# Weight folding moved between two groups of zero products, and x stored by chunks, in an eight-core attention kernel

## The diff under test

The transposed x lies in DRAM as four pieces of 128 features by 512 keys, each piece contiguous, where it was one array of 128 rows of 2048. The host makes that layout. The three loads read from it: chunk 0, chunk 1, and chunks 2 and 3 together. On TensorE eight zero products stand ahead of the folds instead of sixteen, and four more behind the folds, ahead of the wait for chunk 0 of x. The four write bank `KEY_BANKS[1]`, which is 7.

```diff
-WARM_UP = 16
+WARM_UP, WARM_MORE = 8, 4
...
-                sp.dma_start(x_sb[:, chunk(0)], xT[:, chunk(0)]).then_inc(x_loaded[0], 16)
+                sp.dma_start(x_sb[:, chunk(0)], xT[0]).then_inc(x_loaded[0], 16)
                 sp.dma_start(sel_sb[QUICK_ROWS], sel[QUICK_ROWS]).then_inc(sel_loaded, 16)
-                sp.dma_start(x_sb[:, chunk(1)], xT[:, chunk(1)]).then_inc(x_loaded[1], 16)
-                sp.dma_start(x_sb[:, 2 * CH:], xT[:, 2 * CH:]).then_inc(x_loaded[2], 16)
+                sp.dma_start(x_sb[:, chunk(1)], xT[1]).then_inc(x_loaded[1], 16)
+                sp.dma_start(x_sb[:, 2 * CH:].rearrange("p (c s) -> p c s", s=CH),
+                             xT[2:NC].rearrange("c p s -> p c s")).then_inc(x_loaded[2], 16)
...
                 dots(0, 1, F_V, start=False).then_inc(dots_full, 1)
                 fold(Q_BANK, 0, F_V, P).then_inc(value_folded, 1)
 
+                for _ in range(WARM_MORE):
+                    zero_product(KEY_BANKS[1])
                 pe.wait_ge(x_loaded[0], 16)
                 pe.wait_ge(keys_w, 1)
...
-        own = {"xT": x[order].T, "x_own": x[order[0:SQ]], "tables": tables.reshape(P, 2, CH)}
+        own = {"xT": x[order].T.reshape(D, NC, CH).transpose(1, 0, 2), "x_own": x[order[0:SQ]], "tables": tables.reshape(P, 2, CH)}
```

## The program it belongs to

```python
x = L0_attn_x                                  # (1, 2048, 128), float32
ct_q, ct_kv = x @ Wd_q_w + Wd_q_b, x @ Wd_kv_w + Wd_kv_b          # 64 wide
query = heads(ct_q @ Wu_q_w + Wu_q_b) + heads(_rope(ct_q @ Wq_r_w + Wq_r_b, cos, sin))
key = heads(ct_kv @ Wu_k_w + Wu_k_b) + heads(_rope(x @ Wk_r_w + Wk_r_b, cos, sin))
value = heads(ct_kv @ Wu_v_w + Wu_v_b)          # 16 heads of 8
attn = softmax(einsum('bhqd,bhkd->bhqk', query, key) / sqrt(16 + 64 + 64))
out = merge(einsum('bhqk,bhkd->bhqd', attn, value)) @ Wo_w + Wo_b
x = layernorm(x + out)
xd, wd = mx_fp6(x), mx_fp6(weight)              # FP6 grid, blocks of 32, dequantised
x = layernorm(x + xd @ wd.T + bias)
```

## Where the time went without the edit

| | |
|---|---|
| median of 3 runs (lowest to highest) | 136.61 us (136.25 to 136.64) |
| the profiled execution's own time | 136.44 us |
| its span on the slowest core | 134.6 us |
| PE (TensorE) busy | 116.9 us (87%) |
| DVE (VectorE) busy | 104.0 us (77%) |
| ACT (ScalarE) busy | 89.7 us (67%) |
| all zero products, L393, 41 of them | 12.3 us |
| bytes moved by DMA | 7.28 MB |

### Profiler output for the unedited kernel

One profiled execution on the slowest core, in us unless ns is written; L12 is line 12 of the kernel. 1 busy time (PEld: TensorE's weight loads), 2 busy tenths in 40 slices (PEclk: granted clock), 3 DMA queues, 4 the chain that ended last, 5 costly groups with the idle time before them and its releaser, 6 DMA issues.

```text
span 134.6 us, 3083 instructions; the slowest of 8 cores (132.6 to 134.6 us)
## 1 busy us (share of the span) xinstructions
PE 116.9 (87%) x1146; PEld 48.5 (36%) x1146; DVE 104.0 (77%) x191; ACT 89.7 (67%) x174; POOL 37.3 (28%) x121
## 2 busy tenths in 40 slices
PE   7998996999879989987989999999999889996230
PEld 2364432447553333332333333334333233542120
DVE  3028777899999886796899989998995954299773
ACT  4025776643569798996998999899997979400100
POOL 7200000004360052697826106105406411002000
PEclk9999999999999999999999999999999999999755
DMA  4894434234989720000012210000000000000001
GB/s 124 103 268 127 126 73 151 72 80 124 178 146 133 118 84 5 0 2 5 0 25 38 73 44 5 0 0 5 2 0 5 0 0 5 0 0 2 0 0 39
DMA packets 4244, 7.28 MB, mean 54 GB/s; under 512 B 722, under 2 KB 2914, under 8 KB 4134
## 3 DMA queue, kind: packets, MB, share of 16 engines
q1 hardware_dynamic: 4230, 7.09, 24.3%
HBM read 5.65 MB, written 1.43 MB: 53 GB/s over the span
## 4 chain that ended last, share of the span: by engine, by line
PE 50%; DVE 27%; ACT 10%; issue 6%; POOL 5%; DVEq 0%; POOLq 0%
DVE pmax L848 15%; PE ps L592 11%; PE ps L575 8%; PE ps L544 7%; ACT probs L764 6%; PE ps L393 5%; PE ps L437 4%; PE ps L489 3%; PE ps L409 2%; PE ps L496 2%; POOL QS L1073 2%; ACT k_bf L729 1%; DVE mrows L862 1%; DVE nt L959 1%; PE ps L417 1%
## 5 line engine op out<-in xcount | busy, mean ns | idle before, releaser
L848 DVE TENSOR_REDUCE pmax<-ps 128x2 f32<-128x1024 f32 x64 | 74.8, 1214 | 8.4 <-PE ps L544 8.3
L764 ACT ACTIVATE probs<-ps 128x512 f32<-128x512 f32 x128 | 68.2, 604 | 6.1 <-PE ps L575 5.8
L592 PE MATMUL ps<-probs,VS 128*9 128x256 f32 x512 | 39.5, 381 | 2.5 <-ACT outT L769 2.2
L575 PE MATMUL ps<-QS,KS 51*128 51x256 bf16 x256 | 36.0, 272 | 2.7 <-DVE pmax L848 2.0
L544 PE MATMUL ps<-KS,QS 51*128 51x512 bf16 x128 | 34.0, 383 | 0.8 <-ACT KS L733 0.6
L575 PEld LDWEIGHTS ps<-QS,KS 51*128 51x128 bf16 x256 | 14.0, 94 | 30.6 <-DVE pmax L848 13.6
L1059 POOL TENSOR_TENSOR mparts<-negm,zeros 128x4 bf16<-128x4 f32 x8 | 1.7, 212 | 56.3 <-DVE negm L855 56.3
L1073 POOL COPY QS<-mrows 3x64 bf16<-3x64 bf16 x64 | 14.8, 232 | 7.0 <-DVE mrows L862 3.7
L592 PEld LDWEIGHTS ps<-probs,VS 128*9 128x9 f32 x512 | 7.9, 88 | 16.5 <-ACT probs L764 10.0
L544 PEld LDWEIGHTS ps<-KS,QS 51*128 51x128 bf16 x128 | 9.9, 93 | 9.5 <-ACT KS L733 3.6
L393 PE MATMUL ps<-warm 128*128 128x512 bf16 x41 | 12.3, 466 | 1.0 <-DVE warm L816 1.0
(11 more groups left out here) (125 smaller groups left out, 96.6 us busy)
## 6 DMA issues: line engine op xcount, KB each, us to landing
k_parts<-k_bf SPq DMA_DIRECT2D x8, 120.0 KB
late_sb<-w_late SPq DMA_DIRECT2D x1, 579.5 KB, 11.2
KS<-k_parts SPq DMA_DIRECT2D x6, 96.0 KB
KS<-k_parts SPq DMA_DIRECT2D x2, 288.0 KB
x_sb<-xT SPq DMA_DIRECT2D x2, 256.0 KB, 5.9
x_sb<-xT SPq DMA_DIRECT2D x1, 512.0 KB, 8.5
tab_sb<-tables SPq DMA_DIRECT2D x1, 512.0 KB, 12.6
KS<-k_parts SPq DMA_DIRECT2D x2, 192.0 KB
```

What stands on the lines that cost most here:

```text
L575: mm = pe.matmul(bank(b)[:, half * SQ:(half + 1) * SQ], KS[rows, unit, kb * P:(kb + 1) * P], QS[rows, unit, :], start=True, stop=True)
L592: mm = pe.matmul(ps[tile * QUAD:tile * QUAD + VW, PVB, 0:SQ], VS[:, 2 * pairs + half, 2 * unit + g, :], probs[:, j % PROBS, g, half * SQ:( ...
L764: act.activation(probs[:, j % PROBS, g, :], bank(b), ACT.Exp, scale=INV_TEMP).then_inc(ring_read, 1)
L848: dve.tensor_reduce(pmax[:, unit % 2, 2 * qt:2 * qt + 2, kc], ps[:, b:b + 2, :], AX.X, ALU.max).then_inc(r_used, 1)
```

## Expected

TensorE alone was taken to bound the opening: eight zero products to 4.3 us, folds to 6.3, four products to near 7.6, first product with x about 7.7 instead of 8.55, gaining 0.8 us; forecast 135.8 us, range 135.0 to 137.4.

## On the chip

The edit hardly moved the run time (+0.4%).

The changed kernel takes 137.06 us (median of 20 runs, 136.32 to 145.34) where the kernel before takes 136.41 us (median of 20); the ratio is 1.004, 95% interval 1.0026 to 1.0054. It is slower by 0.4%. In the one run of 145.34 us the cores of one die had a lower granted clock (0.84 to 0.86), and ratios, intervals and the spans over several executions are taken without such runs. The profiled execution took 137.15 us, its span on the slowest core is 135.3 us.

The account below looks back on a forecast made before the run.

Parts of the forecast that it names:

- 25% for a loss: Whole kernel: chance 0.25 of slower by over 0.3%, beside 0.62 for faster and 0.13 for within 0.3%.
- TensorE alone sets the start: Opening: only TensorE sets the pace to the first product with x at 8.55 us; weights and x land earlier.
- sixteen products run mostly at the lower speed: Opening before the change: sixteen zero products from 0.99 us take 6.57 us; the higher speed comes just before the folds.
- the layout buys nothing by itself: Loads of x: chunk 0 is there near 5.5 us, chunks 1 and 2 have slack, so faster layout alone gains nothing.
- The price of 0.41 us for a zero product: Opening: 6.57/16 = 0.41 us per zero product, so eight take 3.3 us and end at 4.3 us.
- the folds would take about 2 us at the lower speed: Folds behind eight zero products: about twice their earlier 0.99 us, ending at 6.3 us.
- the moment of the rise: Opening on TensorE: the higher speed comes at 6.94 us, read from a load of weights taking 0.12 us, not 0.15.
- four products in 1.3 us with the last ones fast: Zero products behind the folds: from 6.3 us, two pass 6.94 us, the others end near 7.6 us at higher speed.
- 0.8 us earlier: First product with x moves from 8.55 to about 7.7 us, and nearly all of that gain arrives at the end.
- a way to the other side: Opening: small folds delay higher speed some 3 us, start about 8.1 us, 1.5 us or more lost, about 137.6 us; slower: 0.25.

## Looking back

### Why the prediction was wrong

It forecast 135.8 us, a gain, with 25% for a loss; the kernel got slower, 137.06 against 136.41 us. That lies inside the stated range of 135.0 to 137.4 us, but on the other side of the kernel before.

The main cause: the eight zero products end, at 4.59 us, before TensorE has reached its higher speed on all cores, and the folds that come next (small float32 products of the weights alone, on half of the rows) do not lift it as zero products do. On a core whose speed had not risen by about 5.5 us it rose only after 9.5 us, and there the folds, the four zero products behind them and the first projection of x all ran at the lower level. With all twelve zero products ahead of the folds no core rose after about 7 us and the time was 136.34 us; with four of those twelve on 64 rows in place of 128 three cores rose at about 13.8 us and the time was 137.71. Early folds alone do not make the loss, though: with eight zero products ahead of them and none behind, three cores still rose late, but started with x at 6.39 us instead of 8.21, and the time was 136.41 us, that of the kernel before. What turns the earlier start into a loss is that the late cores also pay 1.82 us for the four products behind the folds.

- That TensorE alone sets the start, and that sixteen products run mostly at the lower speed, was right for the slowest core. Three of the other cores waited for x, which the prediction, from one core, did not see. With the new layout alone they no longer waited and the time was 136.61 us, ratio 1.000: as forecast, the layout buys nothing by itself.
- The price of 0.41 us for a zero product was a mean over sixteen, the last of them fast. Eight took 3.60 us and not 3.3, so the folds began at 4.59 us, not 4.3.
- That the folds would take about 2 us at the lower speed was right: 1.81 us.
- The step that failed is the moment of the rise. The prediction took 6.94 us, read from one core, as a fixed time that work of any kind would reach. The eight cores of the profile before rose at 4.0 to 7.0 us, each at a time of its own, and what runs up to that moment matters. The forecast of four products in 1.3 us with the last ones fast became 1.82 us, all slow, and the first projection took 1.72 us instead of 1.07. The start with x came at 8.21 us and not at 7.7.
- The sum, from the slowest core before to the slowest after: folds start 2.97 us earlier; folds 0.82 us longer; four zero products 1.82 us; first projection 0.65 us longer; 0.09 us more up to the first row maximum on VectorE. Together 0.41 us later; that maximum moved from 14.14 to 14.54 us. The span grew by 0.7 us, as behind the first maximum it took 120.8 us where it had taken 120.5; these 0.3 us are not explained. The forecast had been 0.8 us earlier.
- The prediction had named a way to the other side: small folds on half of the rows, a rise some 3 us later, a start with x at about 8.1 us (it was 8.21), 137.6 us. Its outcome came, but not quite its reason, that the folds do not hold TensorE busy: on the slowest core TensorE was busy for 1.90 of the 1.90 us around the folds. Its size was too large, 137.6 against 137.06 us, since only the first projection, 0.65 us, and little behind it paid for the low speed. Its chance was too small: each of the eight cores rises at a moment of its own, and one late core is enough. Over 19 executions the slowest core had a median span of 135.3 us, where the kernel before has 134.7, while the median of all cores fell from 134.0 to 133.1.

The Trainium skill, in "TensorE: Matmul & The Clock Gate", section "What's actually happening", states that the low clock is the default, that activity of TensorE releases it, and that the moment varies, by 500 ns either way, with where the first product falls. The traces agree that it varies, but by more: the first product stands at 0.99 us on every core of the profile before and the rise came at 4.0 to 7.0 us, a spread of 3 us. The measured spread is the one to reckon with here.

### What to carry to other kernels

Read the clock of TensorE from the distance of equal products, on every core and not only on the slowest, since the moment of its rise differs from core to core and a kernel on eight cores pays for the latest. Here the products that came once small work had broken the run of zero products only took time: with eight ahead of the folds and four behind the kernel took 137.06 us, with the same twelve all ahead 136.34, with eight ahead and none behind 136.41. Zero products that are to lift the clock should stand in one run and on all rows: four of the twelve on half of the rows made it 137.71 us. Neither of the two better kernels is clearly faster than the one before, with sixteen zero products ahead: twelve ahead has a ratio of 0.9975 (0.994 to 1.0011), and for eight ahead and none behind the ratio on record is 0.9952 (0.9916 to 0.9988) while the medians are 136.41 and 136.42 us.

### What the hardware showed that was not expected

- Four bfloat16 zero products on 64 rows take the same 1.82 us as four on 128 rows and count as busy in the profile, but three cores of eight then stayed at the lower level to about 13.8 us. Which share of the folds' own effect comes from their rows was not settled: with folds on all rows two cores rose inside them at about 6.1 and 6.2 us, and two whose weights landed at 5.0 us or later rose only at about 13 us.
- The granted clock reads 1.00 in the opening of the changed kernel while products of 512 columns begin every 0.43 us. With twelve zero products ahead of the folds it reads 0.50 at 38 to 40 us on one core, where the speed has fallen.
- The clock also fell in the middle of the kernel on single cores. With twelve zero products ahead of the folds it fell at about 37 us on one core, in a stretch with TensorE busy for 1.53 of 2 us; that core took 88.31 us from its first maximum to the end of its last where another, busy for 1.47 of 2 us and at full clock, took 86.77. With eight ahead and none behind it fell at about 37 us on the core that was then the slowest, 135.5 us against 133.8 and 133.9 on two that had started alike. What decides on it is open.
- In the kernel with eight zero products ahead and none behind the folds, a core that was fast by 4.6 us and then waited for x from 5.6 to 6.98 us fell back to the lower level at about 8.0 us.
- With x in pieces of its own in DRAM the quickest of its loads took 3.2 to 4.2 us over the eight cores (3.2 to 5.2 with the layout alone changed), with x as rows of 2048 it took 4.3 to 7.0.
